# Graph attention over eight batches: the row factor by way of memory, and products over every eighth column

## The edit

For batches 2 to 7, `g_col` (128 x 8) is written to a row in memory, in the order partition, tile, and read back from there into all 128 partitions of an SBUF tile `g_wide`. ScalarE copies that into `g_row` once the last weights of the batch before are made. The column p * 8 + t of the row belongs to the node t * 128 + p. So the host lays the adjacency's columns of these batches in the same order, and a product takes every eighth column of the weights, from column i on. The transposes stay for batches 0 and 1. Both transfers are issued on the queue of the loads, ahead of them.

```diff
+            def spread_factor(n):
+                sp.wait_ge(factors_ready, n + 1)
+                sp.dma_start(g_rows[n].rearrange("o (p t) -> (o p) t", t=TILES), g_col[:, :]).then_inc(g_written, 16)
+                sp.wait_ge(g_written, 16 * (n - SPREAD + 1))
+                sp.wait_ge(g_filled, n)
+                sp.dma_start(g_wide[:, :], g_rows[n].to_broadcast([P, N])).then_inc(g_spread, 16)
...
             for n in range(BATCHES):
+                if SPREAD <= n + 1 < BATCHES:
+                    spread_factor(n + 1)
                 if n + 3 < BATCHES:
                     load_x(n + 3)
...
             def exp_factors(n):
                 act.wait_ge(wh_ready, n + 1)
+                wait(act, g_written, 16 * (n - SPREAD))
...
+            def copy_factor(n):
+                act.wait_ge(g_spread, 16 * (n - SPREAD + 1))
+                act.wait_ge(weighted, TILES * n)
+                nc.scalar.activation(g_row[:, :], g_wide[:, :], ACT.Copy).then_inc(g_filled, 1)
...
                     mark_edges(n + 1, 2)
+                    if n + 1 >= SPREAD:
+                        copy_factor(n + 1)
                     mark_edges(n + 1, 3)
...
             def product(n, i, jt):
                 alone = n == LAST and i == TILES - 1
-                return nc.tensor.matmul(bank_of(i, n), weights[:, jt, i * P:(i + 1) * P], v[:, n % 2, jt],
+                rows = weights[:, jt, i * P:(i + 1) * P]
+                if n >= SPREAD:
+                    rows = weights[:, jt].rearrange("j (p t) -> j t p", t=TILES)[:, i]
+                return nc.tensor.matmul(bank_of(i, n), rows, v[:, n % 2, jt],
...
                 sum_source(n, 5)
-                fill_g(n + 1)
+                if n + 1 < SPREAD:
+                    fill_g(n + 1)
                 finish_tiles(n)
...
+    mixed = turned.reshape(batches, 128, nodes // 128, nodes // 128, 128).swapaxes(3, 4).reshape(turned.shape)
+    turned = np.concatenate([turned[:2], mixed[2:]])
```

More of the change, by code:

```diff
@@ L12, with graph_attention_kernel @@
 AX = mybir.AxisListType
-def graph_attention_kernel(nc, x, adj, adj_turned, params, out):
+def graph_attention_kernel(nc, x, adj, adj_turned, params, g_rows, out):
     BATCHES, P, TILES, D = x.shape
@@ L37, in graph_attention_kernel @@
     LAST = BATCHES - 1
+    SPREAD = 2
     STREAMED = TILES - 2
@@ L71, in graph_attention_kernel @@
         g_col = sb("g_col", [P, TILES])
+        g_wide = sb("g_wide", [P, N])
         tiny_row = sb("tiny_row", [P, 2, NW])
@@ L106, in graph_attention_kernel @@
         g_filled, v_ready = sem("g_filled"), sem("v_ready")
+        g_written, g_spread = sem("g_written"), sem("g_spread")
         g_head_filled, head_weighted = sem("g_head_filled"), sem("head_weighted")
@@ L339, in mark_edges, with negative_part, exp_of_negative_part @@
                                      scale=LARGE).then_inc(edges_ready, 1)
-            def exp_of_negative_part(n):
+            def negative_part(n):
                 act.wait_ge(y_ready, n + 1)
                 nc.scalar.activation(ey[:, :], y[:, :], ACT.Relu, scale=-1.0).then_inc(neg_ready, 1)
+            def exp_of_negative_part(n):
                 act.wait_ge(neg_ready, n + 1)
@@ L386, in _ @@
                 if n > 0:
+                    negative_part(n - 1)
+                if n > 0:
                     exp_of_negative_part(n - 1)
@@ L858 @@
         args.append(nc.dram_tensor(f"in_{name}", value.shape, mybir.dt.from_np(value.dtype), kind="ExternalInput").ap())
+    args.append(nc.dram_tensor("g_rows", (batches, 1, nodes), FP32, kind="Internal").ap())
     args.append(nc.dram_tensor("out", rows.shape, FP32, kind="ExternalOutput").ap())
```

## What the kernel has to compute

```python
def reference(x, adj, W, a):              # x (8, 1024, 128), adj (8, 1024, 1024) int32
    h = relu(layernorm(x))
    Wh = einsum('bni,oi->bno', h, W)
    si, sj = Wh @ a[0, :128], Wh @ a[0, 128:]
    e = leaky_relu(si[:, :, None] + sj[:, None, :], negative_slope=0.2)
    attention = softmax(where(adj > 0, e, -9e15), axis=-1)
    return x + elu(einsum('bij,bjo->bio', attention, Wh))
```

## The kernel as it stood

| what | value |
|---|---|
| time, median of 3 | 165.16 us (164.92 to 165.16) |
| profiled execution | 165.9 us, its span 164.0 us |
| TensorE matmuls | 154.4 us busy, 94% |
| VectorE | 138.2 us, 84% |
| ScalarE | 108.2 us, 66% |
| GpSimd | 60.7 us, 37% |
| chain that ended last | TensorE 91%, VectorE 4%, ScalarE 2% |
| of it, products L717 and g_row L709 | 67% and 4% |
| DMA | 42.32 MB, mean 258 GB/s |

### Profiler output for the unedited kernel

The page is one execution under the profiler, slowest core; times in us unless marked ns, Lnnn a source line. Parts: engine busy times, 40 slices in busy tenths (PEclk is TensorE's granted clock), DMA queues, the critical chain, the costliest instruction groups (busy, mean ns, idle before and its releaser), DMA issues.

```text
span 164.0 us, 3386 instructions
## 1 busy us (share of the span) xinstructions
PE 154.4 (94%) x1349; PEld 152.9 (93%) x1349; DVE 138.2 (84%) x253; ACT 108.2 (66%) x158; POOL 60.7 (37%) x43
## 2 busy tenths in 40 slices
PE   7989999999999999999999999999999999999900
PEld 7979999999999999999999999999999999999900
DVE  1849978999989988999889988999889448997880
ACT  3189869869958499449948598549949866050350
POOL 2435030453462606371453516280454026312220
PEclk9999999999999999999999999999999999999985
DMA  5999999999999994499709992599311000300321
GB/s 164 316 412 425 425 422 416 418 418 420 428 412 367 421 420 184 143 401 420 318 6 342 416 418 110 178 402 424 152 56 76 0 0 2 132 0 0 134 93 41
DMA packets 7794, 42.32 MB, mean 258 GB/s; under 512 B 864, under 2 KB 1504, under 8 KB 3808
## 3 DMA queue, kind: packets, MB, share of 16 engines
q1 hardware_dynamic: 7776, 42.08, 64.5%
HBM read 37.88 MB, written 4.19 MB: 257 GB/s over the span
## 4 chain that ended last, share of the span: by engine, by line
PE 91%; DVE 4%; ACT 2%; issue 1%; DVEq 0%
PE acc L717 67%; PE prep L693 8%; PE prep L682 4%; PE acc L757 4%; PE g_row L709 4%; DVE xn L609 1%; PE prep L700 1%; DVE num L589 1%; DVE hT L595 1%; PE prep L702 1%; DVE y L602 1%; ACT y L397 1%; PE prep L717 1%; ACT wh L315 1%; DVE rden L593 0%
## 5 line engine op out<-in xcount | busy, mean ns | idle before, releaser
L717 PE MATMUL acc<-v,weights 128*128 128x129 f32 x1008 | 118.6, 275 | 0.0
L717 PEld LDWEIGHTS acc<-v,weights 128*128 128x128 f32 x1008 | 115.4, 192 | 0.5 <-issue 0.2
L481 DVE SCALAR_TENSOR_TENSOR weights<-g_row,q_col,edges 128x1024 f32<-128x1024 f32 x63 | 78.1, 1273 | 4.1 <-PE g_row L709 4.0
L338 ACT ACTIVATE edges<-adj_cols 128x2048 bf16<-128x2048 int32 x31 | 59.0, 1907 | 24.4 <-DVE weights L481 22.4
L248 POOL TENSOR_TENSOR v<-wh,b_col 128x1032 f32<-128x1032 f32 (+2 forms) x9 | 15.4, 1720 | 40.4 <-ACT b_col L332 40.4
L254 POOL TENSOR_TENSOR y<-num,rden 128x1024 f32<-128x1024 f32 x7 | 13.3, 1896 | 23.6 <-DVE rden L505 23.6
L260 POOL TENSOR_TENSOR res<-ey,xs 128x1024 f32<-128x1024 f32 x7 | 16.5, 2356 | 14.0 <-DVE ey L509 14.0
L243 POOL TENSOR_TENSOR rstd<-var,neg_half 128x8 f32<-128x8 f32 (+1 forms) x9 | 13.5, 1503 | 14.6 <-DVE var L443 14.2
L454 DVE SCALAR_TENSOR_TENSOR xn<-xs,stats,rstd 128x128 f32<-128x128 f32 x64 | 18.0, 340 | 0.3 <-POOL rstd L243 0.3
L693 PE MATMUL prep<-w_all,hT 128*128 128x130 f32 x128 | 15.9, 276 | 0.1
L693 PEld LDWEIGHTS prep<-w_all,hT 128*128 128x128 f32 x128 | 15.0, 191 | 0.4 <-ACT hT L300 0.3
(11 more groups left out here) (52 smaller groups left out, 78.8 us busy)
## 6 DMA issues: line engine op xcount, KB each, us to landing
adj_cols<-in_adj_turned SPq DMA_DIRECT2D x31, 1024.0 KB, 13.0
xs<-in_x SPq DMA_DIRECT2D x7, 512.0 KB, 5.8
out<-res SPq DMA_DIRECT2D x7, 512.0 KB, 3.0
adj_cols<-in_adj_turned SPq DMA_DIRECT2D x2, 512.0 KB, 6.6
xs<-in_x SPq DMA_DIRECT2D x2, 256.0 KB, 2.9
out<-xn SPq DMA_DIRECT2D x2, 192.0 KB, 3.1
w_all<-in_params SPq DMA_DIRECT2D x1, 129.0 KB, 3.7
out<-xn SPq DMA_DIRECT2D x2, 64.0 KB, 3.8
```

The source lines that it names most:

```text
L338: nc.scalar.activation(edges[:, 2 * c:2 * c + 2], adj_cols[:, slot], ACT.Relu, scale=LARGE).then_inc(edges_ready, 1)
L481: nc.vector.scalar_tensor_tensor(weights[:, jt], g_row[:, :], q_col[:, n % 2, jt:jt + 1], edges[:, jt], ALU.max, ALU.min).then_inc(weighte ...
L717: return nc.tensor.matmul(bank_of(i, n), weights[:, jt, i * P:(i + 1) * P], v[:, n % 2, jt], start=jt == 0 and (i % 3 == 0 or alone), stop ...
```

## Measured

| what | before | after |
|---|---|---|
| time, median | 165.07 us | 257.54 us (256.04 to 258.8) |
| ratio, 95% interval | | 1.56, 1.5496 to 1.5703 |
| span of the profiled execution | 164.0 us | 256.8 us |
| products L717, now L744, busy | 118.6 us | 213.2 us |
| mean granted clock | 0.985 | 0.985 |

The changed kernel is 92.5 us slower. The mean granted clock is the same before and after, so the clock is not the cause.

The account below looks back on a forecast made before the run. TensorE was taken to bound the kernel: 0.87 us of transposes a batch less 0.2 us lost gives 6 x 0.67 = 4.0 us saved, 165.16 - 4.0 = 161.2 us, range 159.9 to 167.

Parts of the forecast that it names:

- the cost of the stepped weight load: TensorE's products in batches 2 to 7: the 161.2 us forecast added no time for taking every eighth column.
- The rival: Products of batches 2 to 7: a stepped load taking 135 ns would add 18 us, about 179 us; chance of slower 0.29.
- Removing the transposes: TensorE, batches 2 to 7: eight transposes into g_row go, 0.87 us a batch, 6 x 0.87 = 5.2 us.
- The detour through memory: Row factor, batches 2 to 7: copied banks come 0.1 to 0.3 us late; 0.2 of 0.87 us lost each batch.
- the loop from factors to factors: Transfers, VectorE's weights, copies of the banks and two products in each batch: about 17.1 us, close to TensorE's 17.29.
- TensorE's 17.29: TensorE's own work per batch without the transposes: 17.29 us, where row fills began 18.16 us apart.
- room on ScalarE: ScalarE idles 2.34 us before one edges activation, so the added copy of about 1.04 us was said to fit.
- the store's row: Profile row of a 512 KB store landing in 3.0 us, cited in estimating when the wide row arrives.
- The 2 us for the small write: The 4 KB write of the row factor to memory: estimated at 2 us to landing.
- the forecast 5 to 5.5: Write and read one after the other: wide row there some 5 to 5.5 us after the factors.
- The loads start some 8 us later: Loads in each batch: start some 8 us later and still have most of a batch's slack.

## Looking back

### Why the prediction was wrong

**Main cause.** The step that failed is the cost of the stepped weight load. The prediction's sum put it at nothing, without a reason: TensorE was to load every eighth column of the weights as fast as neighbouring ones, so 161.2 us was expected and 257.54 us came. In the trace after the change the matmul instructions of these products follow each other every 238 ns, where the kernel before had 111.6. Six batches have 128 such instructions each: 6 x 128 x 0.1267 us = 97.3 us. The transposes taken out give back 6 x 0.87 = 5.2 us, which leaves 92.1 us, and 92.5 were measured. The step alone, put into the kernel before, made it 260.38 us, 95.2 us more. The other half of the change, with neighbouring columns, took 167.57 us. That 92.1 and 92.5 lie so close is in part luck: 2.1 of the 97.3 us are hidden at the end of the last batch, and the changed kernel waited 3.3 us for the row of batch 2.

**Why the load is slow.** In fp32 16 bytes hold four columns. A load of 128 columns touches 64 stretches of 16 bytes with a step of two, 96 with three and 128 with four or eight. The runs gave 118.1, 174.1, 233.1 (step of four) and 238.3 ns (eight) per instruction, so 1.81 to 1.86 ns for each stretch. The 5 ns between four and eight are not explained by the count. Neighbouring columns touch 32 and would need some 60 ns by this; the measured 111.6 ns there are set by something else. So with neighbouring columns this cost is hidden, with a step of two it is just about the longer of the two, and beyond that the load sets the pace. A cost per column that grows with the distance up to 16 bytes and then stops gives the same four numbers; no run tells it from a cost per stretch. The Trainium skill, SBUF - State Buffer, in the paragraph on cachelines under Door 1, says that lines are of 16 bytes and that at least two accesses must fall in one for full rate. By that rule a step of two columns is free and one of four is not. The traces agree in the main: 118.1 ns is 6% above 111.6, and 233.1 is more than twice as much. The same paragraph puts the free step at four fp32; here four took 233.1 ns, and the measurement decides. How one stretch comes to cost 1.8 ns inside the chip no run shows.

**The rival had the right mechanism and the wrong size.** The prediction named the stepped load as the way to the other side, but with 135 ns and 179 us; the chance of a slower kernel, for any reason, was 0.29. The 135 ns rested on no row. Measured were 238 ns and 257.54 us, so even the rival lay 79 us short, and the range ended at 167.

**Removing the transposes is worth 5.2 us: right.** With the row's read left out, and neighbouring columns, the kernel took 160.31 us beside 165.16, which is 4.85 us less. Between 67 and 77 us the chain was TensorE's alone once more.

**The detour through memory costs 0.2 us a batch: wrong.** With neighbouring columns the sum asked for 161.2 us, and 167.57 us came. The prediction put the loop from factors to factors at 17.1 us, below TensorE's 17.29. From one copy of the row to the next it measured 18.75 us in one batch, and 17.42 to 18.76 over the run, where the kernel before took 18.16 us a batch. Two things were missed. The larger, as the chain shows it and without a run that tests it alone, is ScalarE's order. The edges activation, which waits for the batch's fourth weights and lasts 1.9 us, stands ahead of the wh copies that the factors need, so copy, VectorE's work, edges, wh copies and factors take 12.85 us, where the forecast left 11.6 to 12.1 for all but the transfers. The 2.34 us of idle before such an activation, which were read as room on ScalarE, are this same wait for VectorE's weights. The smaller is the read of 512 KB. It took 4.3 to 4.5 us where the next loads are issued 0.4 us behind it, and 3.3 us for the last batch, which has no loads behind it; so the 3.0 us of the store's row were nearly right for a read alone, and the loads behind it go with about 1 us more. The 2 us for the small write were too high (1.4 us), an error in the other direction, so that both transfers together took 5.7 to 5.9 us against the forecast 5 to 5.5. With the read left out, it was 17.41 us from copy to copy.

**The loads start some 8 us later and keep most of a batch's slack: wrong in the kernel with neighbouring columns.** There they are issued 14.6 us after the batch's row stands ready to be copied (80.32 and 65.69 us), where the kernel before issued them 3.1 us after its transposes began (67.50 and 64.38), so 11.5 us later. ScalarE then waited for adjacency in five batches, 0.8 to 2.3 us each, where the kernel before has no such wait past 34 us. None of the five lies on the chain that ended last, so it is not shown that they cost time. In the changed kernel itself the lateness is hidden: a batch lasts 33.6 us (from 71.35 to 104.93 us, the starts of the same VectorE instruction in two batches), and the row was late only for batch 2, by 3.3 us.

### What to carry to other kernels

A layout that is free to write may be dear to read as the stationary operand: an fp32 weight load wants at least two of its columns in each 16 bytes, and here each stretch of 16 bytes touched cost about 1.8 ns from a step of two columns on. Before giving TensorE a step in order to save transposes, multiply the number of weight loads by the difference; 768 loads at 127 ns each weighed 97 us against 5.2 saved. When a factor goes by way of memory, close the loop through every engine's own order of instructions, since an activation that merely stands ahead in the queue counts as much as one that is needed: here 1.9 us of an 18.75 us loop. And idle time before an instruction is room only if nothing behind it in the order is wanted sooner.

### What the runs showed of the hardware that was not expected

- Pitch of fp32 matmuls with 128 stationary and 129 moving columns, by the step of the stationary columns: 1: 111.6 ns, 2: 118.1, 3: 174.1, 4: 233.1, 8: 238.3.
- The pitch of the stepped loads did not depend on other engines' work: it was 239.5 ns over 64 instructions with VectorE idle for 6 of their 15.3 us, and 238.4 ns over 32 with VectorE busy almost throughout. VectorE's own rows did not slow either: the weights' mean was 1273 ns before and 1274 after.
- A 4 KB write to memory, 32 bytes from each partition, landed in 1.39 to 1.6 us in most batches, in 2.4 to 2.6 us in the last batch and once in 3.16 us, with a DMA share of only 0.05 to 0.2 around these; why they took longer is open.
- The broadcast read of 512 KB from one row of 4 KB landed in 3.3 us with no load issued behind it and in 3.8 to 4.6 us with loads issued 0.4 us behind it, in the kernel with neighbouring columns and in the changed one.
